# Windowed attention cut to 64 queries by 128 keys: score tiles of 64x64, values kept in two alignments, the maximum subtracted on VectorE

### What does this kernel compute?

```python
# HEADS = 8, DIM_HEAD = 64, WINDOW = 64, QK_SCALE = 8.0
bq = q.reshape(b, h, w, WINDOW, d) * QK_SCALE
bk, bv = look_around(k by windows), look_around(v by windows)   # the window before and its own: 128 keys
sim = jnp.einsum('bhwid,bhwjd->bhwij', bq, bk)
mask = (i < j) | (i > j + WINDOW) | (j == -1)
sim = jnp.where(mask, -jnp.finfo(sim.dtype).max, sim)
attn = jax.nn.softmax(sim, axis=-1)
out = jnp.einsum('bhwij,bhwjd->bhwid', attn, bv)
```

### Which lines change?

Each unit is now worked as two windows of 64 queries, each against the 128 keys that its mask can let through. The turned keys are kept plainly, in one row of all tokens with 64 zeros ahead of them. The scores of one head and window are one product of a 64x64 tile with 128 columns; window w lies in columns w * 128 on, and head e in partitions e * 64 on. The values are projected twice, once by the chunk's tokens and once shifted back by 64, so that the 128 keys of each window stand on the 128 partitions. Two transposes and four products of 65 columns replace the four transposes and four products of 130. VectorE now subtracts the maximum from all 256 columns, in place of computing a bias, and ScalarE takes one exponential for each unit in place of two.

```diff
--- before.py
+++ after.py
@@ -168,7 +168,7 @@
         return a.reshape(NF, C, -1).transpose(1, 0, 2).reshape(C, -1).astype(f32)
 
 
-    tq, tk = i[:, None], np.arange(2 * P)[None, :] - P
+    tq, tk = i[:, None] % WINDOW, np.arange(2 * WINDOW)[None, :] - WINDOW
     seen = (tk <= tq) & (tq - tk <= WINDOW)
     seen = np.stack([seen & (tk >= 0), seen], 1)
     mask = np.where(seen, 0, -1e30).reshape(P, -1).astype(f32)
@@ -1321,13 +1321,13 @@
     per_layer = {"wqkv": [P, 3 * INNER], "wo": [P, 4, D], "cos": [P, NF, 2, DK], "sin": [P, NF, 2, DK],
                  "scales": [P, 2, DK], "w1": [P, 2 * HID], "w2": [P, 3, D], "lngb": [P, 2], "b1": [P, 6], "b2": [P, D]}
     kept = {k: [sb(f"{k}{layer}", shape) for layer in range(DEPTH)] for k, shape in per_layer.items()}
-    for k, shape in {"ident": [P, P], "moved": [P, 2, P], "mask": [P, 2, 2 * C], "x0": [P, NF, D], "x": [P, NF, D],
+    for k, shape in {"ident": [P, P], "moved": [P, 2, P], "mask": [P, 2, 2 * WINDOW], "x0": [P, NF, D], "x": [P, NF, D],
                      "xt": [P, NF * C + 1], "minus_half": [P, 16]}.items():
         kept[k] = sb(k, shape)
 
 
-    kept["kbd"] = [sb(f"kbd{c}", [P, PAIRS, 2, C]) for c in range(NF + 1)]
-    kept["v"] = [sb(f"v{c}", [P, H, DK + 1]) for c in range(NF + 1)]
+    kept["kt"] = sb("kt", [P, PAIRS, WINDOW + NF * C])
+    kept["v"] = [sb(f"v{c}", [P, 2, H, DK + 1]) for c in range(NF)]
     return kept
 
 
@@ -1434,11 +1434,9 @@
 
             nc.gpsimd.memset(kept["xt"][:, 0:1], 0.0)
             nc.gpsimd.memset(minus_half[:], -0.5).then_inc(q["started"], 1)
-            for c in range(NF + 1):
-                nc.gpsimd.memset(kept["kbd"][c][:], 0.0)
-                nc.gpsimd.memset(kept["v"][c][:], 1.0 if c < NF else 0.0).then_inc(q["started"], 1)
-            pool.wait_ge(q["started"], NF + 2)
-            nc.gpsimd.memset(kept["v"][NF][:, :, DK:DK + 1], 1.0)
+            nc.gpsimd.memset(kept["kt"][:, :, 0:WINDOW], 0.0)
+            for c in range(NF):
+                nc.gpsimd.memset(kept["v"][c][:] if c == 0 else kept["v"][c][:, :, :, DK:DK + 1], 1.0).then_inc(q["started"], 1)
             for c in range(NF):
                 rsqrt_of(pool, nc, rstd[:, c:c + 1], mv[:, c, 1:2], 1e-5, minus_half[:, 0:1], q["mv_ready"], c + 1,
                          q["p_step"], q["rstd_ready"], apart)
@@ -1512,11 +1510,10 @@
         ss = sb("ss", [P, NF, 2 * AH])
         rn = sb("rn", [P, NF, 2 * AH])
         qt = [sb(f"qt{c}", [P, PAIRS, C]) for c in range(NF)]
-        kbd, v = kept["kbd"], kept["v"]
-        sim = [sb(f"sim{b}", [P, 2 * 2 * C]) for b in range(ROOMS)]
-        pt = [sb(f"pt{b}", [P, 2 * 2 * C]) for b in range(ROOMS)]
+        kt, v = kept["kt"], kept["v"]
+        sim = [sb(f"sim{b}", [P, 2, C]) for b in range(ROOMS)]
+        pt = [sb(f"pt{b}", [P, 2, C]) for b in range(ROOMS)]
         top = sb("top", [P, UNITS * NF, 2])
-        bias = sb("bias", [P, UNITS * NF, 2])
         oh = [sb(f"oh{c}", [P, AH, AD + 1]) for c in range(NF)]
         rec = sb("rec", [P, NF, AH])
 
@@ -1526,7 +1523,7 @@
         on, ont = [a[:, 0:INNER] for a in qk_flat], [a[:, 0:INNER] for a in rot_flat]
         names = ("kept_in tables ht_ps ht_copied qk_ps qk_copied v_ps v_copied "
                  "sq_ready ss_ready clipped rn_ready sin_ready cos_ready summed rot_ready qkt_ps qkt_copied "
-                 "sim_ps masked topped bias_ready exp_ready pt_ps pt_copied pv_ps pv_copied "
+                 "sim_ps masked topped lowered exp_ready pt_ps pt_copied pv_ps pv_copied "
                  "rec_ready on_ready ont_ps ont_copied wo_ps x_ready").split()
         q = {n: sem(n) for n in names}
         apart = sem("apart")
@@ -1575,7 +1572,11 @@
                     else:
                         take_room(q["v_copied"], n + 1)
                     nc.tensor.matmul(ps_start[n][:, 0:512], ht[:, n * C:(n + 1) * C], wqkv[:, 1024:1536], start=True,
-                                     stop=True).then_inc(q["v_ps"], 1)
+                                     stop=True)
+                    own = slice(WINDOW if n == 0 else 0, P)
+                    first = n * C - WINDOW
+                    nc.tensor.matmul(ps_start[n][own, 512:1024], ht[:, max(first, 0):first + P], wqkv[:, 1024:1536],
+                                     start=True, stop=True).then_inc(q["v_ps"], 1)
                 elif stage == "turn":
                     take_room(q["qkt_copied"], n + 1)
                     pe.wait_ge(q["rot_ready"], n + 1)
@@ -1597,29 +1598,29 @@
                     if n >= ROOMS:
 
                         pe.wait_ge(q["pv_copied"], n - ROOMS + 1)
-                    out = ps[b].rearrange("p (e w c) -> p e w c", e=2, w=2)
-                    nc.tensor.matmul(out[:, :, 0], qt[c][:, pair, :], kbd[c - 1][:, pair], start=True, stop=True)
-                    nc.tensor.matmul(out[:, :, 1], qt[c][:, pair, :], kbd[c][:, pair], start=True,
-                                     stop=True).then_inc(q["sim_ps"], 1)
+                    for w in range(2):
+                        for e in range(2):
+                            own = slice(e * AD, (e + 1) * AD)
+                            first = c * C + w * WINDOW
+                            mm = nc.tensor.matmul(ps[b][own, w * C:(w + 1) * C], qt[c][own, pair, w * WINDOW:(w + 1) * WINDOW],
+                                                  kt[own, pair, first:first + C], start=True, stop=True)
+                    mm.then_inc(q["sim_ps"], 1)
                 elif stage == "turn_probs":
                     b = n % ROOMS
                     pe.wait_ge(q["exp_ready"], n + 1)
-                    for j in range(4):
-                        tr = nc.tensor.transpose(ps[b][:, j * C:(j + 1) * C], sim[b][:, j * C:(j + 1) * C], ident[:])
+                    for w in range(2):
+                        tr = nc.tensor.transpose(ps[b][:, (2 + w) * C:(3 + w) * C], sim[b][:, w, :], ident[:])
                     tr.then_inc(q["pt_ps"], 1)
                 elif stage == "weigh":
                     (c, pair), b = divmod(n, UNITS), n % ROOMS
                     pe.wait_ge(q["v_copied"], c + 1)
                     pe.wait_ge(q["pt_copied"], n + 1)
                     for e in range(2):
-
-
-                        o = e * (2 * C - (AD + 1))
-                        both = slice(2 * pair, 2 * pair + 2)
-                        nc.tensor.matmul(ps[b][:, o:o + 2 * (AD + 1)], pt[b][:, 2 * e * C:(2 * e + 1) * C],
-                                         v[c - 1][:, both, :], start=True, stop=False)
-                        mm = nc.tensor.matmul(ps[b][:, o:o + 2 * (AD + 1)], pt[b][:, (2 * e + 1) * C:(2 * e + 2) * C],
-                                              v[c][:, both, :], start=False, stop=True)
+                        for w in range(2):
+                            own = slice(w * WINDOW, (w + 1) * WINDOW)
+                            mm = nc.tensor.matmul(ps[b][own, e * (AD + 1):(e + 1) * (AD + 1)],
+                                                  pt[b][:, w, e * WINDOW:(e + 1) * WINDOW], v[c][:, 1 - w, 2 * pair + e, :],
+                                                  start=True, stop=True)
                     mm.then_inc(q["pv_ps"], 1)
                 elif stage == "turn_out":
                     take_room(q["x_ready"], n + 1)
@@ -1654,31 +1655,33 @@
                                          ACT.Square).then_inc(q["sq_ready"], 1)
                 elif stage == "values":
                     act.wait_ge(q["v_ps"], n + 1)
-                    nc.scalar.activation(v[n][:, :, 0:AD], ps_start[n][:, 0:512].rearrange("p (h d) -> p h d", h=AH),
-                                         ACT.Copy).then_inc(q["v_copied"], 1)
+                    if n == 0:
+                        nc.scalar.activation(v[n][WINDOW:, 1, :, 0:AD],
+                                             ps_start[n][WINDOW:, 512:1024].rearrange("p (h d) -> p h d", h=AH), ACT.Copy)
+                        nc.scalar.activation(v[n][:, 0, :, 0:AD], ps_start[n][:, 0:512].rearrange("p (h d) -> p h d", h=AH),
+                                             ACT.Copy).then_inc(q["v_copied"], 1)
+                    else:
+                        nc.scalar.activation(v[n][:, :, :, 0:AD].rearrange("p j h d -> p (j h) d"),
+                                             ps_start[n][:].rearrange("p (n d) -> p n d", d=AD),
+                                             ACT.Copy).then_inc(q["v_copied"], 1)
                 elif stage == "turn":
                     act.wait_ge(q["qkt_ps"], n + 1)
                     nc.scalar.activation(qt[n][:].rearrange("p g c -> p (g c)"), ps_chunk[:, 0:512], ACT.Copy)
-                    for e in range(2):
-                        own = slice(e * AD, (e + 1) * AD)
-                        cp = nc.scalar.activation(kbd[n][own, :, e, :],
-                                                  ps_chunk[own, 512:1024].rearrange("p (g c) -> p g c", g=PAIRS),
-                                                  ACT.Copy)
```

(28 more changed lines are left out.)

### What did one profiled run look like?

How to read it: one execution, slowest core, us unless ns; L and a number is a source line. 1 busy time by engine, 2 the same in 40 slices (tenths; PEclk the granted TensorE clock), 3 DMA queues, 4 the chain that set the end, 5 groups by cost and what they waited for, 6 DMA issues and landing times. The chain is left out here.

```text
span 1412.7 us, 44306 instructions; the slowest of 8 cores (1395.9 to 1412.7 us)
## 1 busy us (share of the span) xinstructions
PE 990.3 (70%) x19786; PEld 812.2 (57%) x19786; DVE 1063.2 (75%) x1557; ACT 553.6 (39%) x792; POOL 702.3 (50%) x667
## 2 busy tenths in 40 slices
PE   2352608568567786877978878797887468866895
PEld 1122307366556666757867676785777337843783
DVE  6573388999998998898989989897894256435643
ACT  1344205235145253441633525254244255525651
POOL 3200815635634867758696685777810373017302
PEclk9565556666676767758777686866767778867886
DMA  3001000000000000000000000000000610000000
GB/s 73 0 30 39 8 3 6 3 6 5 5 6 3 3 7 5 8 5 8 5 10 9 5 8 6 10 4 10 8 3 7 176 46 0 1 1 0 1 1 10
DMA packets 42653, 19.20 MB, mean 14 GB/s; under 512 B 32806, under 2 KB 40144, under 8 KB 42464
## 3 DMA queue, kind: packets, MB, share of 16 engines
q1 hardware_dynamic: 41600, 16.01, 4.6%
q10 hardware_dynamic: 864, 0.36, 0.1%
HBM read 12.59 MB, written 3.77 MB: 12 GB/s over the span
## 5 line engine op out<-in xcount | busy, mean ns | idle before, releaser
L1100 POOL TENSOR_TENSOR delta_rotated<-delta_x,cs 128x512 f32<-128x512 f32 x208 | 284.9, 1390 | 251.0 <-ACT delta_x L990 228.9
L1132 POOL TENSOR_TENSOR delta_w<-delta_v,modew 128x512 f32<-128x512 f32 x64 | 86.0, 1370 | 173.2 <-PE ps_chain L866 173.2
L1103 POOL TENSOR_TENSOR delta_kq<-delta_rotated 128x256 f32<-128x256 f32 x208 | 153.5, 758 | 0.0
L797 PE MATMUL ps_wide<-delta_kq 64*64 64x128 f32 (+1 forms) x2048 | 95.7, 353 | 71.0 <-DVE delta_akq L1178 70.6
L1015 ACT ACTIVATE delta_akq<-delta_invt 32x1024 f32<-32x1024 f32 x64 | 129.4, 2022 | 4.9 <-DVE delta_invt L1247 3.5
L1193 DVE STREAM_TRANSPOSE delta_blk<-delta_akq 32x1024 f32<-32x1024 f32 x64 | 128.5, 2007 | 1.7
L797 PEld LDWEIGHTS ps_wide<-delta_kq 64*64 64x64 f32 x2048 | 78.3, 202 | 86.2 <-DVE delta_akq L1178 85.2
L812 PE MATMUL ps_room<-turn,delta_kq 64*64 64x64 f32 x1920 | 47.8, 259 | 109.8 <-DVE delta_kt L1257 98.8
L1202 DVE TENSOR_TENSOR delta_terms<-delta_blk,delta_inv 128x2 f32<-128x2 f32 (+14 forms) x240 | 115.2, 480 | 8.3
L812 PEld LDWEIGHTS ps_room<-turn,delta_kq 64*64 64x64 f32 x1920 | 43.1, 169 | 113.2 <-DVE delta_kt L1257 100.4
L866 PE MATMUL ps_chain<-delta_w,delta_akq 64*64 64x64 f32 x2048 | 94.0, 276 | 17.9 <-ACT delta_akq L1030 17.9
(11 more groups left out here) (266 smaller groups left out, 2373.9 us busy)
## 6 DMA issues: line engine op xcount, KB each, us to landing
delta_since<-scratch_rows_s SPq DMA_DIRECT2D x128, 5.0 KB
kept_wqkv<-in_wqkv SPq DMA_DIRECT2D x2, 768.0 KB
wh<-in_Wh SPq DMA_DIRECT2D x10, 128.0 KB, 3.8
scratch_rows_s<-setup_rows SPq DMA_DIRECT2D x2, 640.0 KB
scratch_o_s<-delta_across SPq DMA_DIRECT2D x20, 64.0 KB, 2.2
scratch_gate_s<-setup_gate SPq DMA_DIRECT2D x2, 400.0 KB, 2.7
mix_oin<-scratch_o_s SPq DMA_DIRECT2D x1, 768.0 KB, 6.5
kept_w<-in_w SPq DMA_DIRECT2D x2, 341.0 KB
```

The lines of the kernel that those rows point to most:

```text
L797: mm = nc.tensor.matmul(wide_kq[half(r), mode_at(e, g), 0:both, :], of_head[:, 0, :], of_head[:, 0:both, :], start=True, stop=True)
L1100: nc.gpsimd.tensor_tensor(rotated[r][:], x, cs[:, :, 2 * b + r], ALU.mult).then_inc(q["rot_product"], 1)
L1103: nc.gpsimd.tensor_tensor(kq[n.n % 2][:, 2 * b + r, :, j, :], rotated[r][:, 0], rotated[r][:, 1], ALU.add).then_inc(done, 1)
L1132: nc.gpsimd.tensor_tensor(w_[b][:], times(v_[:, b, :], M), over(modew[:, b * M:(b + 1) * M], DV), ALU.mult).then_inc(q["vm_ready"], 1)
```

### What were the times without the change?

| | |
|---|---|
| median of 3 runs | 1410.59 us (1410.43 to 1431.65) |
| the profiled execution: time, and span of its slowest core | 1414.48 us, 1412.7 us |
| spans of cores 0 to 3, granted clock | 1395.9 to 1401.9 us, 0.736 to 0.742 |
| spans of cores 4 to 7, granted clock | 1405.0 to 1412.7 us, 0.707 to 0.710 |
| TensorE busy | 990.3 us (70%) |
| VectorE busy | 1063.2 us (75%) |
| ScalarE busy | 553.6 us (39%) |
| GpSimd busy | 702.3 us (50%) |

### Did it help?

The edit saved 0.73% of the run time.

| | before | after |
|---|---|---|
| median of 20 runs each | 1409.00 us | 1398.54 us |
| ratio of after to before | | 0.9927 (95% interval 0.9906 to 0.9949) |
| the profiled execution: time, span of its slowest core | 1414.48 us, 1412.7 us | 1401.42 us, 1399.6 us |
| TensorE busy, granted clock of the two dies | 990.3 us, 0.741 and 0.708 | 954.4 us, 0.728 and 0.723 |
| VectorE, ScalarE, GpSimd busy | 1063.2, 553.6, 702.3 us | 1055.8, 522.1, 697.1 us |

The ratio and its interval leave out the executions in which a die was granted a lower clock and took over 1% longer. The kernel is faster by 10 us, where 38 were forecast and 1350 to 1390 us were given as the range. On core 5 the two attention blocks took 220.5 us before and 210.9 us after, each from its first transpose to the first product of the feed-forward block.

The account below looks back on a forecast made before the run. TensorE was taken to bound the attention layers, then VectorE. Chunk 4's earlier start (15 us) plus last chunk and drain (6 to 7), minus 3 for value product and clock: about 19 us a layer, 38 for both, so 1372 us (1350 to 1390).

Parts of the forecast that it names:

- TensorE bounds the layers once they are under way: Two attention layers at the end: TensorE is the limit once under way, busy 23.97 of 25 us at granted clock 0.81.
- chunk 4 can begin 15 us earlier, as GpSimd's last rotation is done by then: Last rotation ends at 1192.15, so chunk 4 can begin near 1197 instead of 1212.8, gaining 15 us.
- a unit takes 1.3 us of TensorE and 1.4 us of VectorE, and VectorE becomes the limit: Per attention unit: TensorE drops from 2.7 to about 1.3 us; VectorE's three passes, 1.4 us with gaps, then limit.
- a chunk of 14.5 us becomes 9.5 us: Attention chunk: with VectorE at 1.4 us a unit, plus turns, join and divide, 14.5 us becomes about 9.5.
- 3 us a layer off for the second value product and the clock together: Added TensorE work of 1 to 1.4 us a chunk, mostly at the start, and less granted clock: minus 3 us.
- VectorE's third pass costs its 0.42 us: Each unit: 256 columns take 0.42 us on VectorE; mask, maximum and subtraction together make 1.3 us.
- The drain: End of each attention layer: the last chunk and the drain gain another 6 to 7 us.

### Why was the prediction wrong?

The forecast was 1372 us, with a gain of 38; the kernel took 1398.54 us, 10 us less than before. The direction was right and the range was not.

**The main cause.** The change took work from TensorE, and TensorE's work was not what the layer was made of. In the first 57 us of a layer of some 105, a chain through VectorE, ScalarE and TensorE sets the pace, in which each engine waits for the one before. The change did not shorten it: one round took 16.4 to 18.3 us before and 17.5 to 18.9 us after, since the value products gave back what the smaller score tiles saved. With the second one, and at a falling clock, they took 3.61 us of a round where they had taken 1.97. Behind it, TensorE with less work and a longer wait for the division (1.62 us for 1.30) was granted less clock: 0.76 to 0.84 where it had been 1.00. Filling its waits with products that nobody reads made the changed kernel 13.1 us faster and left the kernel before as it was (1.0014, 0.9987 to 1.0041). Undoing a new pass over the scores on VectorE gave 10.7 us, and both together 18.0 us. Leaving out the second value product gave 8.4 us.

**Forecast: TensorE bounds the layers once they are under way.** This was the first step that failed. It was read from one window of 25 us late in the layer, in which TensorE was busy 23.97 us, and stretched over the whole layer. With 12.7 us of squares added on ScalarE, and nothing on TensorE, the kernel before took 12.4 to 15.7 us more (ratio 1.0112, 1.0064 to 1.0160, for the larger). On core 5 the turned queries of chunk 2 were copied at 55.8 us of the first layer before and 57.3 us after, and at 53.6 and 56.4 us of the second.

**Forecast: chunk 4 can begin 15 us earlier, as GpSimd's last rotation is done by then.** GpSimd was indeed done, on core 5 15.8 us ahead of need in the kernel before and 14.0 in the one after, and it was never the limit. The forecast looked for the next limit at the end of one engine's work instead of following who waits for whom. The turned queries of chunk 4 were copied 2.2 us earlier (83.5 for 85.7), not 15.

**Forecast: a unit takes 1.3 us of TensorE and 1.4 us of VectorE, and VectorE becomes the limit.** The sizes held: 1.34 to 1.40 us from unit to unit at the higher clock, with VectorE's three passes at 0.42 us each. The limit was not VectorE. TensorE's own steps fill that time (0.58 us for the scores, 0.39 for the weighing, 0.37 to 0.43 for the two turned tiles), and with VectorE's third pass undone it stayed at 1.34 to 1.41 us. The saving was sized on core 7, whose granted clock was 0.81, from 2.7 us a unit. Core 5 at 1.00 took 2.2 us a unit before (0.87 us for the scores, 0.89 for the weighing, 0.44 for the four turned tiles), so that there were 0.9 us of TensorE a unit to gain and not 1.4. The small tiles did run side by side, as the forecast had it: in the trace two passes start 7 ns apart, and such pairs follow each other by 110 ns. What it left out stands at the changes of tile shape, of which a unit now has three and had none. Around each of them the steps are longer by about 0.15 us together, some 0.44 us of the unit's 1.34: four pairs of score passes at 110 ns make 0.44 us and took 0.58. This is read from where the time stands; no run changed the shapes.

**Forecast: a chunk of 14.5 us becomes 9.5 us.** This is the second step that failed, and by the clock. The 14.5 us are core 7's; core 5 at the higher clock took 12.9 us before. In the changed kernel the four steps from unit to unit that make a chunk took 3.58, 2.23, 2.21 and 1.39 us wherever the clock was at its higher level, 9.4 us in all and what was forecast. But a whole chunk took 10.8 to 10.9 us at a granted clock of 0.84 and 12.2 us at 0.72, the latter on core 5. With the waits filled it took 9.9 or 10.0 us and with VectorE's pass undone 9.2 or 9.3 on nearly all cores, both at 1.00. Each chunk has a wait of TensorE for the division (1.62 us), and behind it the same eight score passes took 1.12 us in place of 0.65, which is the lower level (1.2 GHz) in place of the higher (2.4 GHz). The filled waits gave back 6.5 us a layer, on core 5 about half of it by the time that chunk 2's turned queries were copied. By the Trainium skill ("TensorE: Matmul & The Clock Gate", "HAM oscillation — how this bites in real kernels"), thin stretches of matmuls between waits send the array back to half rate again and again. The waits of the kernel in that section are for transfers and longer than those here; the alternation itself is in this trace, with 0.76 to 0.84 granted over stretches of 10 us in the changed kernel, and 1.00 once the waits held products.

**Forecast: 3 us a layer off for the second value product and the clock together.** This term of the sum was too small by its own figures: 1 to 1.4 us a chunk for the value product make 5 to 7 us a layer before any clock. The size was about right: leaving the product out gave 8.4 us, 0.8 us for each of the ten chunks. But it lies in the chain that sets the first half, and the clock came on top, with the 6.5 us a layer that the filled waits gave back.

**Forecast: VectorE's third pass costs its 0.42 us.** Undoing it gave 10.7 us. Six of core 5's 40 subtractions took 1.43 to 1.80 us, each beside an operation of GpSimd on queries and keys. By the Trainium skill ("SBUF — State Buffer", "Who interferes with whom"), a VectorE instruction with two SBUF inputs contends with a GpSimd instruction that reads SBUF, and the second waits for the first to end. The trace agrees for that operation: the subtraction ended 0.28 us behind GpSimd's 1.90 us, all six times, while the mask (one input in PSUM, 0.42 us) and the maximum (0.42 us) never stretched. It does not agree for another: ten subtractions ran beside GpSimd's power of the norms, which also reads SBUF, and took 0.42 to 0.45 us. And the stretches do not explain the cost, as the bias in the subtraction's place was stretched beside it too, six times (6.3 us on core 5 in all, for 6.8). What the pass cost is 0.26 us more wait for each division (1.62 us for 1.36) and other waits of the chain, and with them clock: 0.72 to 0.84 between chunk 3 and chunk 4, where 1.00 was granted without it in 14 of 16 cases.

**The drain** was forecast to give 6 to 7 us a layer with the last chunk. From the copy of chunk 4's turned queries to the last sum it took 20.6 us for 23.5 on core 5, a gain of 2.9 us. The feed-forward block behind it took 1.3 us more both times on core 5, at a granted clock of 0.71 in place of 0.78 in the first and 0.65 in place of 0.68 in the second. With the pass undone and the waits filled, the second block was granted 0.72 there and took 31.8 us for 34.3. That fits the clock as the cause, but no run changed the clock of this block alone.

The losses overlap. The filled waits and the undone pass gave 0.9799 together and not the 0.976 of their sum. So the 28 us that the forecast missed are not split here to the last microsecond.

### What carries over to other kernels?

Before a tuned engine's work is cut, look at several stretches of the stage and at who waits for whom in each: a window in which it is full says nothing of the part in which every engine waits for the next. A cut in TensorE's work that leaves its waits as they are can lose clock, and then the stretch gets shorter by far less than the work does; two windows of the granted clock, and one run with the waits filled, tell this apart. A pass added to an engine that is not the limit still costs, where another engine waits for what stands behind it. And tiles of several shapes in turn have to be priced with the changes between them, not by their columns alone.

### What did the runs show of the hardware?

- Work that nobody reads made a kernel faster: 53 products of 128 columns a layer gave 13.1 us, with a granted clock of 0.92 to 1.00 in place of 0.80 to 0.87 from 57 us of a layer to its last sum. In the kernel before, which was granted 0.93 to 0.96 there on six cores, the same work made no difference in the total.
- The lower clock was met behind a wait of 1.62 us: on core 5 the clock fell at 1204.9 us, within that wait, and the score products that followed took 1.12 us in place of 0.65.
- A VectorE operation on only 128x2 elements (the bias, 0.168 us at its median) took up to 1.27 us with the subtraction undone, and up to 0.80 us in the kernel before, and ended 0.02 to 0.03 us behind GpSimd's operation on queries and keys. Beside GpSimd's power of the norms (128x16 elements, 2.92 us) the subtractions were not stretched.
- 64x64 tiles in two quadrants of TensorE ran side by side, two passes starting 7 ns apart, and so did the 128x64 tiles. But around each change of tile shape about 0.15 us more passed: the score passes took 0.58 us and not the 0.44 us of four pairs at 0.11 us, the weighing 0.39 us and not 0.24, the two turned tiles 0.37 us and not 0.22. In the kernel before, with 128x128 tiles alone, no step between stages was longer than one within them.
